# V product ahead of the first attention, half of a weight sum on GpSimd, and small work moved around the end of that attention

### What does this kernel compute?

```python
# x, ctx: (4, 256, 256); D = 256, 16 heads of 16, F = 1024, 16 experts of width 176
x = x + tanh(g_xattn[0]) * attn0(layernorm(x), ctx)     # q, k with rms norm, v = ctx @ wv.T + bv, softmax, out = o @ wo.T + bo
x = x + tanh(g_ffn[0])   * ffn0(layernorm(x))           # ternary weights, int8 activations
x = x + tanh(g_xattn[1]) * attn1(layernorm(x), ctx)     # q and o projections with int8 weights, one scale per row
x = x + tanh(g_ffn[1])   * moe(layernorm(x))            # top 6 of 16 experts and a shared one

# ffn0
scale = mean(abs(w)) + 1e-5; wq = clip(round(w / scale), -1, 1)      # w_gate, w_up, w_down
y = (silu(q8(x) @ gate_q.T) * (q8(x) @ up_q.T));  out = q8(y) @ down_q.T
# attn1
s = max(max(abs(w), axis=1) / 127, 1e-8);  qw = clip(round(w / s), -127, 127)
```

### Which lines change?

- TensorE makes the V product of layer 0 before the key and query stacks, without its bias; the twelve small products that opened with the bias and 20 of the filler products (`keep_warm`) after them go. The bias enters as two more products of a spread bias column with the output weights, ahead of the output product. 12 filler products are added ahead of the first K product, and 8 ahead of each of the pairs 0 to 4; 8 ahead of the output product go.
- VectorE copies the values before the attention.
- The magnitude sums of gate and up are taken in halves: three on ScalarE (after pairs 2, 3 and 5), and the second half of up on GpSimd, as max(w, 0) * 2 - w and a tree of additions. Their scales come together at pair 7.
- VectorE takes the maxima of the layer 1 weights after the last normalization of attention 0, around the copy of the turned result, and no longer ahead of the last values.
- Some scales of several columns are computed column by column.
- ScalarE sums the down weights ahead of the sign of up. GpSimd rounds up and gate together, sets half of the value pads later, takes its first "low" root ahead of the first int8 chunk, and makes `tri` after that chunk.

```diff
@@ gpsimd
-            for layer in range(2):
-                ins = g.memset(v_aug[layer][:, :], 1.0)
-            ins.then_inc(sem("value_pads"), 1)
-            link(g.memset(tri[:, :], 1.0))
-            g.affine_select(out=tri...).then_inc(sem("tri"), 1)
+            g.memset(v_aug[0][:, :], 1.0).then_inc(sem("value_pads"), 1)
+
+            pool.wait_ge(sem("ld_ffn_u"), 16)
+            n = F
+            up = ffn_raw[:, KC * F + n:KC * F + 2 * n]
+            link(g.tensor_scalar(up_sums[:, 0:n], up, LARGEST, 0.0, ALU.min, ALU.max))
+            link(g.tensor_scalar(up_sums[:, 0:n], up_sums[:, 0:n], 2.0, 1.0, ALU.mult, ALU.mult))
+            link(g.tensor_tensor(up_sums[:, 0:n], up_sums[:, 0:n], up, ALU.subtract))
+            while n > 2:
+                n //= 2
+                link(g.tensor_tensor(up_sums[:, 0:n], up_sums[:, 0:n], up_sums[:, n:2 * n], ALU.add))
+            g.tensor_tensor(wsum[:, 3:4], up_sums[:, 0:1], up_sums[:, 1:2], ALU.add).then_inc(sem("up_sum"), 1)
...
             ternary_round(1)
+            ternary_round(0)
+            g.memset(v_aug[1][:, :], 1.0).then_inc(sem("value_pads"), 1)
...
+            root(low[0], ve[1], "f_var", "f_low", power=c_root)
             pool.wait_ge(sem("w8_scale"), 1)
             int8_weights((0,))
-            ternary_round(0)
-            root(low[0], ve[1], "f_var", "f_low", power=c_root)
+            link(g.memset(tri[:, :], 1.0))
+            g.affine_select(out=tri...).then_inc(sem("tri"), 1)
             int8_weights((1,))
@@ scalar
-                if 1 <= p <= UP_PIECES:
-                    weight_sum(1, "ffn_u", p - 1, UP_PIECES)
-                if p == PAIRS - 1:
-                    weight_sum(0, "ffn_g")
+                if p in (2, 3):
+                    weight_sum(0, "ffn_g", p - 2, SUM_PIECES)
+                if p == 5:
+                    weight_sum(1, "ffn_u", 0, SUM_PIECES)
...
             attention(0, beside_layer_0)
-            ternary_sign(1)
             act.wait_ge(sem("last_head_ps"), 1)
             weight_sum(2, "ffn_d")
+            ternary_sign(1)
@@ vector, before attention 0
+            dve.wait_ge(sem("v0_ps"), 1)
+            dve.wait_ge(sem("value_pads"), 1)
+            v.tensor_copy(values_of(0), bank(KV_BANK)...).then_inc(sem("v0"), 1)
@@ vector, end of attention 0
+                normalize(layer, 0, QUADS - 1)
                 if layer:
-                    normalize(layer, 0, QUADS - 1)
...
-                else:
-                    beside(PAIRS)
                 values(QUADS - 1)
-                if layer == 0:
-                    normalize(layer, 0, QUADS - 1)
                 normalize(layer, QUADS - 1, QUADS)
...
                 if p == 7:
-                    weight_scales(1)
-                if p == PAIRS:
-                    largest_weights(0)
-                    order.after(largest_weights(1))
-                    link(v.tensor_scalar(w8s, wam, 1.0 / 127.0, Q8_EPS, ALU.mult, ALU.max))
-                    v.reciprocal(w8r, w8s).then_inc(sem("w8_scale"), 1)
+                    gate_up_scales()
...
             attention(0, beside_layer_0)
-            weight_scales(0)
+            largest_weights(0)
             dve.wait_ge(sem("oT_ps0"), 1)
             v.tensor_copy(turned[:, :], bank(5, D)).then_inc(sem("oT0"), 1)
+            order.after(largest_weights(1))
+            for c in range(4):
+                scaled = order.mark(v.tensor_scalar(w8s[:, c:c + 1], wam[:, c:c + 1], 1.0 / 127.0, Q8_EPS, ALU.mult, ALU.max))
+            order.after(scaled)
+            v.reciprocal(w8r, w8s).then_inc(sem("w8_scale"), 1)
@@ tensor
             turn(bank(1), xn, ident).then_inc(sem("x0T_ps"), 1)
+            keep_warm(12)
...
             spread(bank(NORM_BANK, D), "norm0", True, True).then_inc(sem("norm0_ps"), 1)
-            for j in range(HALVES):
-                spread(ps[:, KV_BANK, j * D:(j + 1) * D], "v0_b", j == 0)
-            keep_warm(20)
+            pe.wait_ge(sem("ld_v0"), 16)
+            of_context("v0", ps[:, KV_BANK, 0:D], 0)
+            of_context("v0", ps[:, KV_BANK, D:2 * D], 1).then_inc(sem("v0_ps"), 1)
...
                 if p == 0:
-                    pe.wait_ge(sem("ld_v0"), 16)
-                    of_context("v0", ps[:, KV_BANK, 0:D], 0, biased=True, closes=False)
-                    of_context("v0", ps[:, KV_BANK, D:2 * D], 1, biased=True).then_inc(sem("v0_ps"), 1)
+                    pe.wait_ge(sem("v0"), 1)
+                if p <= 4:
+                    keep_warm(8, KV_BANK)
...
-                if p == 5:
-                    weight_sum(1)
+                if p == 6:
+                    pe.wait_ge(sem("wsum"), SUM_PIECES + 1)
+                    pe.wait_ge(sem("up_sum"), 1)
+                    sums_of(0, 2 * SUM_PIECES, GU_SUM_BANK)
...
-            keep_warm(8, 3)
             pe.wait_ge(sem("ld_o0"), 16)
+            for k in range(KC):
+                at = COLUMNS.index("v0_b") * KC + k
+                m.matmul(bank(6, D), cols[:, at:at + 1].broadcast_to([P, P]), w["o0"][:, k * D:(k + 1) * D], start=k == 0, stop=False)
             pe.wait_ge(sem("oT0"), 1)
-            product(bank(6, D), turned, w["o0"], D).then_inc(sem("o0_ps"), 1)
+            product(bank(6, D), turned, w["o0"], D, biased=True).then_inc(sem("o0_ps"), 1)
```

More of the change, by code:

```diff
@@ L39 @@
 BC = -(-BW // P)
-UP_PIECES = 4
+SUM_PIECES = 2
 EARLY = 3
@@ L43 @@
 GATE_BY_DVE = (8,)
-SUM_TURN = (1, 0, 2)
+SUM_TURN = (0, 0, 1)
 GU = KC * 2 * BW
@@ L58 @@
 MASK_CEIL = 3.0e38
+LARGEST = 3.4028234663852886e38
 WIDE = ["k1_b", "v1_b", "o0_b", "q1_b", "o1_b"]
@@ L150, in build @@
         ffn_w = sb("ffn_w", 3 * KC * F, BF16)
+        up_sums = ffn_w[:, 2 * KC * F:3 * KC * F].bitcast(F32)
         silu_f, t_f, rounded = probs[:, 0:F], pT[:, 0:F], masked_s[:, 0:F]
@@ L204, in build @@
         am_h, s_h, rs_h, sc_d = cut(1), cut(1), cut(1), cut(1)
-        wsum, wscale, wrs, sc_gu = cut(2 + UP_PIECES), cut(3), cut(3), cut(2)
+        wsum, wscale, wrs, sc_gu = cut(2 * SUM_PIECES + 1), cut(3), cut(3), cut(2)
         wam, w8s, w8r = cut(4), cut(4), cut(4)
@@ L225, in build @@
         PV_BANK, O_BANK = (1, 1, 2, 0), (5, 5, 5, 4)
-        WSUM_BANK = (1, 0, 3)
-        def wsum_columns(i):
-            return ((UP_PIECES,), range(UP_PIECES), (1 + UP_PIECES,))[i]
+        GU_SUM_BANK, D_SUM_BANK = 0, 3
         def hi_by_act(j):
@@ L322, in _ @@
                 g.tensor_scalar(ks_h[:, j, :, 2 * HD:3 * HD].bitcast(F32R), ks_h[:, j, :, 0:HD], 1.0, 0.0, ALU.mult, ALU.add).then_inc(sem("k_stack0"), 1)
-            for layer in range(2):
-                ins = g.memset(v_aug[layer][:, :], 1.0)
-            ins.then_inc(sem("value_pads"), 1)
-            link(g.memset(tri[:, :], 1.0))
-            g.affine_select(out=tri.rearrange("p (e f) -> p e f", e=NE), in_=tri.rearrange("p (e f) -> p e f", e=NE), compare_op=ALU.is_gt, fill=0.0,
-                            base=0, pattern=[[-1, NE], [1, NE]], channel_multiplier=0).then_inc(sem("tri"), 1)
+            g.memset(v_aug[0][:, :], 1.0).then_inc(sem("value_pads"), 1)
[9 more added lines that the diff above has]
+            g.tensor_tensor(wsum[:, 3:4], up_sums[:, 0:1], up_sums[:, 1:2], ALU.add).then_inc(sem("up_sum"), 1)
             def ternary_round(i):
@@ L353, in int8_weights @@
                     g.tensor_scalar(sw_diag[:, c * P:(c + 1) * P], ident[:, :], w8s[:, c:c + 1], 0.0, ALU.mult, ALU.add).then_inc(sem("w8_int"), 1)
+            root(low[0], ve[1], "f_var", "f_low", power=c_root)
             pool.wait_ge(sem("w8_scale"), 1)
             int8_weights((0,))
-            ternary_round(0)
-            root(low[0], ve[1], "f_var", "f_low", power=c_root)
+            link(g.memset(tri[:, :], 1.0))
+            g.affine_select(out=tri.rearrange("p (e f) -> p e f", e=NE), in_=tri.rearrange("p (e f) -> p e f", e=NE), compare_op=ALU.is_gt, fill=0.0,
+                            base=0, pattern=[[-1, NE], [1, NE]], channel_multiplier=0).then_inc(sem("tri"), 1)
             int8_weights((1,))
@@ L461, in weight_sum @@
             def weight_sum(i, n, piece=0, of=1):
-                col = wsum_columns(i)[piece]
+                col = SUM_PIECES * i + piece
                 act.wait_ge(sem(f"ld_{n}"), 16)
                 if col:
-                    act.wait_ge(sem("wsum"), col)
+                    act.wait_ge(sem("wsum"), min(col, SUM_PIECES + 1))
                 size = KC * F // of
@@ L706, in _, with weight_scales, gate_up_scales, down_scale @@
             v.tensor_copy(KS[0][:, S:2 * S], ps[:, KS_BANK[0][0], S:2 * S]).then_inc(sem("KS0_dve"), 1)
[L708 to L715, removed]
-                v.reciprocal(wrs[:, part], wscale[:, part]).then_inc(sem("wscale"), 1)
+            dve.wait_ge(sem("v0_ps"), 1)
+            dve.wait_ge(sem("value_pads"), 1)
+            v.tensor_copy(values_of(0), bank(KV_BANK).rearrange("p (t h d) -> p t h d", t=HALVES, d=HD)).then_inc(sem("v0"), 1)
+            def weight_scales(part, total):
```

(42 more changed lines are left out.)

### What did one profiled run look like?

How to read it: one execution, slowest core, us unless ns; L and a number is a source line. 1 busy time by engine, 2 the same in 40 slices (tenths; PEclk the granted TensorE clock), 3 DMA queues, 4 the chain that set the end, 5 groups by cost and what they waited for, 6 DMA issues and landing times.

```text
span 109.0 us, 2397 instructions; the slowest of 8 cores (106.7 to 109.0 us)
## 1 busy us (share of the span) xinstructions
PE 96.3 (88%) x859; PEld 83.0 (76%) x859; DVE 78.2 (72%) x241; ACT 72.1 (66%) x141; POOL 61.0 (56%) x71
## 2 busy tenths in 40 slices
PE   6968899689699999988869879999999999999990
PEld 6946879567478867777857657768989999999890
DVE  5811778899984969885589867468999854869231
ACT  1313567899999867679698989875759877233210
POOL 6022590320775699851999970662079999990000
PEclk9999999999999999999999999999988888888888
DMA  1699975999999999999940000000000000000001
GB/s 52 120 296 311 313 248 222 321 353 389 324 306 322 348 342 336 303 304 304 316 159 0 0 3 6 0 0 0 0 0 0 6 0 0 0 0 0 0 9 48
DMA packets 4044, 16.51 MB, mean 152 GB/s; under 512 B 960, under 2 KB 1344, under 8 KB 2752
## 3 DMA queue, kind: packets, MB, share of 16 engines
q1 hardware_dynamic: 3600, 15.70, 44.1%
q10 hardware_dynamic: 432, 0.66, 2.2%
HBM read 16.22 MB, written 0.13 MB: 150 GB/s over the span
## 4 chain that ended last, share of the span: by engine, by line
PE 52%; DVE 28%; DMA 7%; ACT 5%; issue 5%; SPq 1%; DVEq 0%; ACTq 0%
PE ps L1252 28%; PE ps L1004 7%; DMA w_all<-in_q_w 7%; PE ps L987 4%; DVE nmin L729 3%; PE ps L981 3%; DVE pT L722 3%; DVE masked_s L736 2%; PE ps L1080 2%; ACT probs L527 2%; PE ps L1039 2%; PE ps L1069 2%; DVE pT L834 1%; PE ps L1011 1%; DVE small L837 1%
## 5 line engine op out<-in xcount | busy, mean ns | idle before, releaser
L369 POOL TENSOR_TENSOR moe_lo<-moe,moe_hi 128x704 fp32r<-128x704 f32 (+2 forms) x10 | 17.4, 1758 | 9.4 <-DVE small L958 5.5
L1011 PE MATMUL ps<-zeros 128*128 128x128 bf16 x240 | 18.0, 233 | 1.1 <-DVE zeros L642 1.1
L1011 PEld LDWEIGHTS ps<-zeros 128*128 128x128 bf16 x240 | 16.4, 106 | 1.6 <-DVE zeros L642 1.1
L1080 PE MATMUL ps<-ident,probs 128*128 128x128 f32 x64 | 10.0, 282 | 2.9 <-ACT probs L527 2.7
L1080 PEld LDWEIGHTS ps<-ident,probs 128*128 128x128 f32 x64 | 7.0, 142 | 5.2 <-ACT probs L527 2.8
L615 ACT CAST it_hi<-ps 128x384 fp32r<-128x384 f32 (+1 forms) x8 | 3.5, 452 | 8.9 <-PE ps L1004 8.9
L334 POOL TENSOR_SCALAR ffn_raw<-ffn_raw,small 128x2048 f32<-128x2048 f32 x3 | 5.9, 1974 | 6.2 <-DVE small L716 6.2
L1252 PE MATMUL ps<-moe_lo,x_hi 128*128 128x352 f32 x32 | 8.4, 346 | 0.0
L987 PE MATMUL ps<-w_all,ctxT 128*128 128x256 f32 x32 | 7.8, 382 | 0.5 <-DMA w_all<-in_k_w 0.5
L722 DVE COPY pT<-ps 128x512 f32<-128x512 f32 x11 | 7.6, 687 | 0.7 <-PE ps L1080 0.7
L434 ACT ACT_TABLE_LOAD x5 | 6.4, 1283 | 2.3 <-issue 2.2
(11 more groups left out here) (229 smaller groups left out, 268.6 us busy)
## 6 DMA issues: line engine op xcount, KB each, us to landing
moe<-in_moe SPq DMA_DIRECT2D x4, 1088.0 KB, 20.4
ffn_raw<-in_moe SPq DMA_DIRECT2D x2, 1088.0 KB, 8.9
moe<-in_moe SPq DMA_DIRECT2D x2, 960.0 KB, 22.0
w_all<-in_moe SPq DMA_DIRECT2D x1, 1088.0 KB, 12.9
ffn_raw<-in_ffn_g SPq DMA_DIRECT2D x1, 1024.0 KB, 10.2
ffn_raw<-in_ffn_u SPq DMA_DIRECT2D x1, 1024.0 KB, 13.6
ffn_raw<-in_ffn_d SPq DMA_DIRECT2D x1, 1024.0 KB, 18.7
wide<-in_wide SPq DMA_DIRECT2D x1, 640.0 KB, 16.1
```

Source lines behind the costliest of these rows:

```text
L369: ins = g.tensor_tensor(moe_lo[j][n], moe_raw[j][n], moe_hi[j][n], ALU.subtract)
L1011: m.matmul(bank(b, P), zeros[:, :], zeros[:, :], start=True, stop=True)
L1080: ins = m.transpose(ps[:, LAST_HEAD_BANK if last_head else PT_BANK + p % 2, n * P:(n + 1) * P], probs[:, (p % 3) * 512 + n * P:(p % 3) * 5 ...
```

### How fast was the old version?

| | |
|---|---|
| median of 3 runs | 109.76 us |
| profiled execution, its own time | 110.67 us |
| its span on the slowest core (core 2) | 109.0 us |
| spans of the eight cores | 106.7 to 109.0 us |
| PE, DVE, ACT, POOL busy | 88%, 72%, 66%, 56% |
| granted TensorE clock, core 2 | 1.00 up to 72 us, 0.92 in 72 to 82 us, 0.81 after |

### What did the forecast say?

It took attention 0, a relay between VectorE, ScalarE and TensorE, to set everything behind its end. X 1.05 us earlier, less 0.7 us on GpSimd, gave a net 0.35 us: 109.4 us, range 108.2 to 110.6.

### Faster or slower?

The edit cost 0.55% of the run time.

In the first set of runs the changed kernel took 110.82 us (median of 20 runs, 109.94 to 111.34) against 110.16 us for the kernel before (20 runs), a ratio of 1.0055 with a 95% interval of 1.0035 to 1.0075. Two further sets, each on another chip, gave 0.9989 (0.9958 to 1.0021) and 1.0028 (1.0001 to 1.0055) for the same file (12 runs each), so the three ratios lie between 0.1% faster and 0.6% slower. Medians are of all runs and ratios leave out executions that fell into a slower state, so a ratio need not be the quotient of the medians beside it. The profiled execution took 110.81 us, its slowest core (core 4) spans 108.9 us, and its cores 107.1 to 108.9 us.

What follows compares the result with a forecast made beforehand.

Steps and rivals of the forecast that it cites:

- Attention 0 becomes ScalarE's: Attention 0: ScalarE takes the 1.5 us room with three half sums of about 1.04 us; last exponential near 27.7 us.
- The gain at the end of attention 0: After the last exponential: weighted values about 1.0 us earlier, normalized result near 30.7 against 31.91 us, X 1.05 us earlier.
- a maximum that delays the copy of the turned result: End of attention 0: one maximum now delays that copy by about 0.15 us, leaving X 1.05 us earlier.
- GpSimd gives back 0.7 us: Between GpSimd's roots: int8 chunk (1.3 us) and tri (0.9 us) more, 1.4 us idle; costs 0.7 us.
- The net gain of 0.35 us: Whole kernel: X 1.05 us earlier, less 0.7 us given back on GpSimd, leaves 0.35 us.
- The late sum: GpSimd's up sum, expected at 26.4 us, is late by 1.3 us; pair 6 waits, and the time is 110.7 us.

### Why was the prediction wrong?

**The main cause.** The change won 0.95 us up to the first residual and gave 0.77 us of it back on GpSimd, between its first root and its second: GpSimd had got more work there than it had idle time. With nothing changed but tri (a small mask for the choice of experts) moved out of that stretch, the kernel took 109.64 us (ratio 0.9930) on a chip where the changed kernel took 110.31 us (1.0028) and the kernel before 110.05 us. The last 0.18 us is covered by about 0.2 us more that lies outside every core's span. This accounts for a change that brings nothing; that the first set has it 0.66 us slower than the kernel before is not accounted for.

**Attention 0 becomes ScalarE's: right.** It was said that the room of the moved V product is lost to three half sums of about 1.04 us each, so that the last exponential ends near 27.7 us. The half sums took 1.05 to 1.10 us, and it ended at 27.66 us.

**The gain at the end of attention 0: right in place, 0.1 us too large.** With the gate sum and the maxima gone from ahead of the last values, the normalized result was forecast 1.2 us earlier, at 30.7 us. It came at 30.99 us, which is 0.99 us earlier counted from the query stack. The residual X was forecast 1.05 us earlier and is 0.95 us earlier. The 0.15 us between the two was put on a maximum that delays the copy of the turned result; that copy ended at 31.94 us, and TensorE was busy until 32.34 us with the new products for the bias. The stretch from the normalized result to X is 0.02 us longer than before (2.25 for 2.23 us).

**GpSimd gives back 0.7 us: right in place, 0.77 us in size.** It was said that GpSimd, with an int8 chunk and tri more behind its first root than before and 1.4 us of idle time to take them, reaches its second root late. From the start of the first root to that of the second it now takes 12.35 us without idle time, and took 11.58 us before. The amounts that the forecast named (1.3 and 0.9 us less 1.4 us) add up to 0.8 us, not to 0.7 us. And VectorE had not really waited for that root before: its own reduction ended at 47.72 us and the root at 47.71 us, a tie, so that any delay of the root counts in full.

What was not foreseen is that VectorE is slowed on the way there. A rounding of 512 columns that took 0.49 us took 0.83 us when it started 0.55 us before the end of a GpSimd subtraction, and delayed TensorE's transposes; with the next rounding (0.70 us for 0.60 us) this is the 0.45 us between the two residuals. It is not a second loss on top: after it the variance was still ready 0.39 us before GpSimd's copies ended. Only what GpSimd's own operations were slowed (one from 0.48 to 0.65 us) can have lengthened its chain. No run parts the two, as moving tri took both away. The Trainium skill, "SBUF — State Buffer", section "Who interferes with whom", states that VectorE and GpSimd share one pair of SBUF ports, and that an operation of VectorE which uses it waits while GpSimd holds it; the Trainium skill, "VectorE: DVE Perf Modes", section "Mode 2×_2P", names a tensor-scalar operation on SBUF data as one that reads with both ports. The trace agrees in kind: the rounding ended 0.28 us after the subtraction did, and GpSimd's next operation then took 0.65 us instead of 0.48 us.

**The net gain of 0.35 us: the step that failed.** Two terms were mis-sized and one was missing. Inside the spans 0.18 us was left (0.95 less 0.77 us), half of the forecast. The missing term is the time outside them: the run's time less its slowest span rose from 1.74 us to 1.92 to 1.98 us. The two cancel. The time forecast was 109.4 us and the first set had 110.82 us, 1.42 us more. Of this 0.40 us is the starting point (the kernel before had a median of 110.16 us in that set, not 109.76 us), 0.17 us the gain inside the spans, and about 0.2 us the time outside them. The other 0.65 us or so has no term: it is nearly all of the 0.66 us by which that set has the changed kernel over the kernel before, while two others have it 0.09 us under and 0.26 us over.

**The late sum: a real risk, taken as all or nothing.** The strongest way to the other side was a sum on GpSimd that comes too late. On the profiled slowest core it ended at 25.72 us, in time. On a core of another execution, whose up weights landed at 17.06 us, TensorE waited 1.10 us for it and the core lost 0.85 us. Which cores are hit changes from run to run, and with the sum left out the kernel took 110.58 us against 110.43 us with it, so on that chip it cost nothing that can be measured. But it can fall on the slowest core itself: in three of the eight profiled executions that have the sum, on two other chips, that core lost 0.29, 0.50 and 0.63 us by it.

**What was not looked at.** The 12 filler products ahead of the first K product were in no term of the sum. They delay every core whose weights are there early by 0.6 us (put into the kernel before they moved the shortest span of a profiled execution from 106.7 to 107.3 us), but the slowest core waits for its q weights anyway, and the ratio was 1.0006.

**What stays open.** Where the 0.2 us outside the spans arises: it is there in all nine of the timed sets that have the rest of the change (1.90 to 2.00 us), with and without the fillers, the GpSimd sum or tri moved, and not in the kernel before with the fillers added (1.75 us). And why the first set came out at 1.0055 when the next two gave 0.9989 and 1.0028. Two things may have a part in it. In the first set a core with a mean granted clock near 0.945 was the slowest in 13 of the 20 executions (one of them a tie), and in the other two no core had one; but the seven executions without it still have a median of 110.52 us, and of the kernel before the clocks are known only for the profiled execution (its slowest core at 0.946). And a late sum on the slowest core costs up to 0.63 us, though in the profiled execution of that set it was in time there. Neither was tested on that chip.

### What carries over to other kernels?

A gain on one engine is worth what the next engine in program order can pass on: follow the helper engine from the point of the gain to the next thing that the main chain takes from it, and add up its work and its idle time there. Work that is not needed for long, as tri here, belongs in a stretch where that engine idles (GpSimd had 1.89 us just ahead of its root) and not behind the operation that has been brought forward. And read several cores: on the cores that set the time a delay at the start can be hidden, and on others a sum that is just in time in one profile is late.

### What did the runs show that was not expected?

- A VectorE operation can be stretched by 0.26 to 0.34 us when it comes to run beside a GpSimd one; with GpSimd's work ahead of it 0.8 us shorter, it took its old time again. Here the stretches were hidden behind GpSimd's own chain.
- GpSimd's sum of 1024 columns by a tree takes 9.5 us. Of it the ten additions take 4.7 us, though together they make no more columns than one subtraction of 2.37 us: the six smallest take 0.19 to 0.25 us each, and about 0.07 us passes between one and the next.
- Among the cores of one execution the q product of layer 0 starts between 8.55 and 9.9 us, and this spread, carried to the end, is larger than any term of the change.
